# Four weight matrices by casting DMAs from GpSimd, in a fused recurrent-attention and FFN kernel

## What was changed

Wq, Wk, Wv and Wo no longer go through the ring. GpSimd issues one DMA for each of their tiles, from the f32 tensor in HBM into the bf16 tile in SBUF, and each tile has a semaphore of its own. The first waits for the first x tile, and from the seventh on each waits until the sixth before it has landed. The 24 tiles of Wq, Wk and Wv are issued at the head of the list of steps, among the statistics of x, and Wo's behind step ("qh", 1). The small tables, which SyncE issued behind Wv's last tile, are now issued by it once Wv's fourth tile has landed, ahead of the FFN matrix.

```diff
--- before.py
+++ after.py
@@ -122,8 +122,9 @@
 
 def make_steps():
 
-    s = [("xst", 0), ("xst", 1), ("xn", 0), ("xt", 0), ("xst", 2), ("xn", 1), ("xt", 1), ("xst", 3),
-         ("xn", 2), ("xn", 3)]
+    s = [("ld", WQ, 0), ("ld", WQ, 1), ("xst", 0), ("ld", WQ, 2), ("xst", 1), ("xn", 0), ("xt", 0),
+         ("ld", WQ, 3), ("xst", 2), ("xn", 1), ("xt", 1), ("xst", 3), ("xn", 2), ("xn", 3)]
+    s += [("ld", w, k) for w in (WQ, WK, WV) for k in range(4 if w == WQ else 0, 8)]
 
     s += [("st", WQ, 0, 0), ("st", WQ, 1, 0), ("xt", 2), ("st", WQ, 2, 0), ("st", WQ, 3, 0),
           ("xt", 3), ("st", WQ, 4, 0), ("st", WQ, 0, 1), ("st", WQ, 1, 1), ("st", WQ, 5, 0),
@@ -134,14 +135,15 @@
 
     s += [("small",), ("lp", 0), ("lp", 1), ("t1", 0), ("qh", 0), ("kvd", 0), ("s", 0, 0),
           ("V", 1, 0), ("lm", 0), ("lm", 1), ("s", 0, 1), ("kt", 0), ("V", 1, 1), ("gd", 0, 0),
-          ("qkv", 0), ("sv", 0), ("kvm", 0), ("ost", 0), ("kvd", 1), ("qh", 1), ("wf", 0, 0),
+          ("qkv", 0), ("sv", 0), ("kvm", 0), ("ost", 0), ("kvd", 1), ("qh", 1)]
+    s += [("ld", WO, k) for k in range(8)]
+    s += [("wf", 0, 0),
           ("wf", 0, 1), ("V", 1, 2), ("gd", 0, 1), ("wf", 1, 0), ("wf", 1, 1), ("V", 1, 3),
           ("s", 1, 0), ("no", 0), ("wf", 2, 0), ("wf", 2, 1), ("wf", 3, 0), ("wf", 3, 1), ("s", 1, 1),
           ("kt", 1), ("wf", 4, 0), ("wf", 4, 1), ("nt", 0), ("qkv", 1), ("sv", 1), ("kvm", 1),
           ("ost", 1), ("kvd", 2), ("qh", 2), ("wf", 5, 0), ("wf", 5, 1), ("y", 0), ("wf", 6, 0),
           ("wf", 6, 1), ("wf", 7, 0), ("wf", 7, 1), ("xst", 4), ("no", 1), ("xn", 4), ("F", 0, 0),
           ("xst", 5), ("F", 0, 1), ("xn", 5), ("F", 0, 2), ("F", 0, 3), ("xt", 4), ("xt", 5)]
-    s += [("cast", WO, k) for k in range(8)]
     s += block_steps(1, four("Q", 2) + four("K", 2) + four("O", 0) + four("F", 1) + four("V", 2))
     for b in range(2, NB - 1):
         s += block_steps(b, four("O", b - 1) + four("F", b) + four("Q", b + 1) + four("K", b + 1)
@@ -271,7 +273,7 @@
     s_kt = sem("k_transposed")
     s_nt = sem("o_transposed")
     s_xte = sem("xnt_stored")
-    s_cast = sem("w_cast")
+    s_cast = {(w, k): sem(f"w{w}_{k}_loaded") for w in (WQ, WK, WV, WO) for k in range(8)}
     s_sm = sem("small_cast")
     s_kv0 = sem("kv_zeroed")
     s_u = sem("unit_summed")
@@ -297,9 +299,8 @@
 
 
     LOADS = [("x", t) for t in range(4)]
-    LOADS += [("w", w, k) for w in (WQ, WK, WV, WF) for k in range(8)]
+    LOADS += [("w", WF, k) for k in range(8)]
     LOADS += [("x", 4), ("x", 5)]
-    LOADS += [("w", WO, k) for k in range(8)]
     for b in range(NB):
         LOADS += [("r", b, 0), ("r", b, 1)]
         if 2 * b + 7 < NTILE:
@@ -355,10 +356,11 @@
             return s_ua, 8 * "QKV".index(kind) + 4 * b + u + 1
         return EMPTIED[(kind, b, u)]
 
+
     CASTS = [(w, k) for w in (WQ, WK, WV, WO) for k in range(8)]
 
     def cast_done(w, k):
-        return s_cast, CASTS.index((w, k)) + 1
+        return s_cast[(w, k)], 16
 
     def sp_program(sp):
         sp.dma_start(out=IDB[:], in_=didb).then_inc(s_id, 16)
@@ -368,6 +370,13 @@
             n = RPOS[("r", b, h)]
             sp.dma_start(out=dy[b * 128:(b + 1) * 128, h * 1024:(h + 1) * 1024],
                          in_=RING[n % NRING][:]).then_inc(s_out[n % NRING], 16)
+
+        def src_of(e):
+            if e[0] == "x":
+                return dx[e[1] * 128:(e[1] + 1) * 128, :]
+            if e[0] == "r":
+                return dxt[e[1] * 128:(e[1] + 1) * 128, e[2] * 1024:(e[2] + 1) * 1024]
+            return dws[e[1]][e[2] * 128:(e[2] + 1) * 128, :]
 
         nout = [0] * NRING
         for n, e in enumerate(LOADS):
@@ -380,23 +389,16 @@
                     store(old[1], old[2])
                     nout[i] += 1
                     sp.wait_ge(s_out[i], 16 * nout[i])
-                elif old[1] == WF:
+                else:
                     sp.wait_ge(*EMPTIED[("wf", old[2], 1)])
-                else:
-                    sp.wait_ge(*cast_done(old[1], old[2]))
-            if e[0] == "x":
-                src = dx[e[1] * 128:(e[1] + 1) * 128, :]
-            elif e[0] == "r":
-                src = dxt[e[1] * 128:(e[1] + 1) * 128, e[2] * 1024:(e[2] + 1) * 1024]
-            else:
-                src = dws[e[1]][e[2] * 128:(e[2] + 1) * 128, :]
-            sp.dma_start(out=RING[i][:], in_=src).then_inc(s_ring[i], 16)
-            if e == ("w", WV, 7):
+            if e == ("w", WF, 0):
+                sp.wait_ge(*cast_done(WV, 3))
                 for dst, src in ((WG1L, dwg1), (WG2L, dwg2), (COLS, dcol), (DAUXL, ddaux),
                                  (UAUXL, duaux), (LUPL, dlup), (LDL, dldown)):
                     sp.dma_start(out=dst[:], in_=src).then_inc(s_c, 16)
                 for dst, src in ((MASKT, dmaskt), (LAMQB, dlamqb), (LAMKB, dlamkb), (LAMCB, dlamcb)):
                     sp.dma_start(out=dst[:], in_=src).then_inc(s_m, 16)
+            sp.dma_start(out=RING[i][:], in_=src_of(e)).then_inc(s_ring[i], 16)
         for e in LOADS[-NRING:]:
             if e[0] == "r" and e[1] < NB - 1:
                 store(e[1], e[2])
@@ -707,7 +709,8 @@
                 if kind == "F" and b == 0 and u == 0:
                     pe.wait_ge(*EMPTIED[("wf", 7, 1)])
                 if kind == "O" and b == 0 and u == 0:
-                    pe.wait_ge(*cast_done(WO, 7))
+                    for k in range(8):
+                        pe.wait_ge(*cast_done(WO, k))
                 if kind == "O" and u == 0:
                     pe.wait_ge(s_y, 2 * b + 2)
                 if kind == "Q" and u == 0:
@@ -803,18 +806,20 @@
                 mm.then_inc(s_kvm, 1)
 
     def pool_program(pool):
-        def cast(w, k):
-            pool.wait_ge(*loaded(("w", w, k)))
-            pool.tensor_copy(out=WS[w][:, k * 1024:(k + 1) * 1024],
-                             in_=slot(("w", w, k))[:]).then_inc(s_cast, 1)
-
         pool.memset(KVS[0][:], 0.0).then_inc(s_kv0, 1)
         pool.memset(EXPO[:], -0.5).then_inc(s_expo, 1)
         pool.wait_ge(s_expo, 1)
         for st in STEPS:
             kind = st[0]
-            if kind == "st" and st[3] == 0:
-                cast(st[1], st[2])
+            if kind == "ld":
+                w, k = st[1], st[2]
+                n = CASTS.index((w, k))
+                if n == 0:
+                    pool.wait_ge(*loaded(("x", 0)))
+                if n >= 6:
+                    pool.wait_ge(*cast_done(*CASTS[n - 6]))
+                pool.dma_start(out=WS[w][:, k * 1024:(k + 1) * 1024],
+                               in_=dws[w][k * 128:(k + 1) * 128, :]).then_inc(s_cast[(w, k)], 16)
             elif kind == "small":
                 pool.wait_ge(s_c, 7 * 16)
                 pool.tensor_copy(out=DAUXB[:], in_=DAUXL[:]).then_inc(s_sm, 1)
@@ -825,8 +830,6 @@
                                      in_=A(WG1L, 0, 0, [[64, 8], [1, 64]])).then_inc(s_sm, 1)
                 pool.tensor_copy(out=WG2[:], in_=WG2L[:]).then_inc(s_sm, 1)
                 pool.tensor_copy(out=UAUXB[:], in_=UAUXL[:]).then_inc(s_sm, 1)
-            elif kind == "cast":
-                cast(st[1], st[2])
             elif kind == "xst":
                 t = st[1]
                 pool.wait_ge(s_xmv, t + 1)
```

## The program it belongs to

```python
def layer(x, Wq, Wk, Wv, Wo, Wg1, Wg2, W, b, lora...):     # x: (8, 2048, 1024) f32
    xn = layernorm(x)
    q, k, v = silu(xn @ Wq), silu(xn @ Wk), silu(xn @ Wv)
    o = lightning_attn(q, k, v)          # 16 heads of 64, chunks of 128, decaying state kv
    o = layernorm(o) * gamma + beta
    s = (o * sigmoid(xn @ Wg1 @ Wg2)) @ Wo
    lilora = up_aux @ (lora_up @ (lora_down @ down_aux))
    g = silu(einsum('bsi,oi->bso', xn, W) + b + einsum('bsi,oi->bso', xn, lilora))
    return x + s * g
```

## Where the time went without the edit

| | |
|---|---|
| time before, median of 3 | 417.98 us (417.33 to 418.48) |
| the profiled execution's time, and the span of its slowest core | 419.44 us, 417.8 us |
| spans of the 8 cores | 411.5 to 417.8 us |
| TensorE (PE) busy | 368.0 us, 88% |
| GpSimd (POOL) busy | 162.3 us, 39% |
| VectorE (DVE), ScalarE (ACT) busy | 167.2 us, 182.1 us |
| DMA | 49.18 MB in 15985 packets, mean 118 GB/s |
| chain that ended last | PE 59%, DMA 11%, DVE 10%, issue 8%, POOL 5% |

### One profiled run, no edit

One profiled execution on the slowest core, in us unless ns is written; L12 is line 12 of the kernel. 1 busy time (PEld: TensorE's weight loads), 2 busy tenths in 40 slices (PEclk: granted clock), 3 DMA queues, 4 the chain that ended last, 5 costly groups with the idle time before them and its releaser, 6 DMA issues.

```text
span 417.8 us, 10444 instructions; the slowest of 8 cores (411.5 to 417.8 us)
## 1 busy us (share of the span) xinstructions
PE 368.0 (88%) x3900; PEld 283.8 (68%) x3900; DVE 167.2 (40%) x239; ACT 182.1 (44%) x365; POOL 162.3 (39%) x188
## 2 busy tenths in 40 slices
PE   0399957867999999899998999899989999999874
PEld 0278823336778768785887768785878578867764
DVE  3600002597246436531646144702744153514631
ACT  0313322423562472656164724564274715463360
POOL 1666635416655305440352117140554035211633
PEclk9999996977999999999999999999999999999998
DMA  7999997256851621610143003310230001000202
GB/s 189 322 318 327 317 321 243 102 155 202 251 204 53 170 83 54 202 53 0 52 136 121 0 2 142 115 51 2 76 126 3 0 33 72 3 0 2 102 25 80
DMA packets 15985, 49.18 MB, mean 118 GB/s; under 512 B 1962, under 2 KB 4138, under 8 KB 15936
## 3 DMA queue, kind: packets, MB, share of 16 engines
q1 hardware_dynamic: 15936, 48.51, 35.7%
HBM read 40.11 MB, written 8.39 MB: 116 GB/s over the span
## 4 chain that ended last, share of the span: by engine, by line
PE 59%; DMA 11%; DVE 10%; issue 8%; POOL 5%; ACT 5%; SPq 1%; DVEq 1%; ACTq 0%; POOLq 0%
PE pr L718 32%; PE pr L728 11%; PE pr L609 4%; DMA LDL<-ldownt 4%; DMA RING<-wk 3%; PE po L785 2%; DMA RING<-x 2%; PE pr L740 2%; PE ps L757 2%; POOL QH L862 2%; ACT ON L589 2%; DMA RING<-wq 2%; DVE BSX L423 2%; PE pr L682 1%; DVE SAB L473 1%
## 5 line engine op out<-in xcount | busy, mean ns | idle before, releaser
L881 POOL TENSOR_TENSOR RING<-RING,SG 128x512 f32<-128x512 f32 x28 | 35.8, 1280 | 105.6 <-DVE SG L508 103.3
L718 PE MATMUL pr<-XNT,WF 128*128 128x256 bf16 x512 | 59.3, 277 | 2.7 <-DVE WF L463 2.7
L473 DVE TENSOR_TENSOR SAB<-ps,MASKT 128x1024 bf16<-128x1024 f32 x32 | 39.1, 1223 | 55.8 <-PE ps L757 55.6
L718 PEld LDWEIGHTS pr<-XNT,WF 128*128 128x128 bf16 x512 | 50.1, 99 | 10.7 <-issue 4.2
L718 PE MATMUL pr<-YT,WO 128*128 128x256 bf16 x448 | 53.2, 273 | 0.3 <-DVE YT L496 0.3
L600 ACT ACTIVATE UN<-pr,HALF 128x128 bf16<-128x128 bf16 x128 | 46.4, 474 | 12.6 <-PE pr L609 12.6
L728 PE MATMUL pr<-WV,XNT 128*128 128x512 bf16 x224 | 50.6, 381 | 0.2 <-ACT TH L555 0.2
L718 PEld LDWEIGHTS pr<-YT,WO 128*128 128x128 bf16 x448 | 42.1, 98 | 7.2 <-issue 1.7
L496 DVE SCALAR_TENSOR_TENSOR YT<-TH,UN 128x1024 bf16<-128x1024 f32 x16 | 19.5, 1221 | 67.4 <-ACT UN L600 67.4
L718 PE MATMUL pr<-XNT,WQ 128*128 128x256 bf16 x384 | 45.1, 273 | 0.8 <-ACT XNT L527 0.8
L718 PE MATMUL pr<-XNT,WK 128*128 128x256 bf16 x384 | 44.5, 273 | 0.0
(11 more groups left out here) (92 smaller groups left out, 497.1 us busy)
## 6 DMA issues: line engine op xcount, KB each, us to landing
RING<-x SPq DMA_DIRECT2D x16, 512.0 KB, 6.9
RING<-xt SPq DMA_DIRECT2D x16, 512.0 KB, 4.4
y<-RING SPq DMA_DIRECT2D x14, 512.0 KB, 3.1
RING<-wq SPq DMA_DIRECT2D x8, 512.0 KB, 12.5
RING<-wk SPq DMA_DIRECT2D x8, 512.0 KB, 11.3
RING<-wv SPq DMA_DIRECT2D x8, 512.0 KB, 11.8
RING<-wt SPq DMA_DIRECT2D x8, 512.0 KB, 15.7
RING<-wo SPq DMA_DIRECT2D x8, 512.0 KB, 4.5
```

The costliest lines, as they stand in the source:

```text
L473: dve.tensor_tensor(out=SAB[:, w * 1024:(w + 1) * 1024], in0=PS[:], in1=MASKT[:, w * 1024:(w + 1) * 1024], op=ALU.mult).then_inc(s_mk, 1)
L718: mm = pe.matmul(bank(st)[:, j * 256:(j + 1) * 256], WS[w][:, k * 1024 + oc * 128:k * 1024 + (oc + 1) * 128], src[:, k * 256:(k + 1) * 256 ...
L881: pool.tensor_tensor(out=acc, in0=acc, in1=SG[n % 2][:], op=ALU.add).then_inc(s_res, 1)
```

## A guess before measuring

Fetching was taken to bound the kernel until about 65 us, TensorE's own work after. An earlier start (1.0) plus earlier tables (4.5) gave 5.5 us: 417.98 - 5.5 = 412.5 us, range 408.5 to 420 us.

## Measured

The kernel now needs 0.79% more time.

The changed kernel takes 421.62 us (median of 4, 421.34 to 421.81), the kernel before 418.23 us beside it: ratio 1.0079, 95% interval 1.0052 to 1.0106. It is 3.4 us slower, where 412.5 us was forecast. In some executions the cores of one die run at a lower granted clock and take up to 48 us longer; all times here are medians without those.

The account below looks back on a forecast made before the run.

Parts of the forecast that it names:

- bound by what it fetches until about 65 us: Before the first low-rank matmul: sixteen DMA engines full at 325 to 330 GB/s, TensorE idle 6.93 us for the small tables.
- The small tables land some 5 us earlier: Ahead of the low-rank matmuls: tables issued in their own queue beside Wv's last four tiles; 4.5 of 6.93 us idle gone.
- Wq's first product starts earlier, 1.0 us: At the start: Wq's first tile no longer waits for GpSimd's statistics of four x tiles; at most 2.3 us, 1.0 counted.
- The rival of the prediction: In the weight stream: casting transfers a third slower, 43 us in place of 32, time about 423 us; slower had chance 0.25.
- Behind that point nothing: Behind about 65 us: TensorE's own work sets the end, Wo's removed casts free only GpSimd; no gain expected.
- The clock behind the idle time: Just behind TensorE's idle time before the low-rank matmuls: a clock of 0.66, for which the prediction counted nothing.

## Looking back

### Why the prediction was wrong

**The main cause.** The changed kernel is 3.4 us slower (421.62 against 418.23 us) because its stream of weights is interrupted at 16 to 20 us. GpSimd issues the weight DMAs in the order of its own work, and Wq's fifth tile stands behind the statistics of the fourth x tile. The four tiles already issued ran out meanwhile, and the DMA engines moved 136 and 35 GB/s in two stretches of 2 us. With Wq's fifth and sixth tile issued between the statistics, and nothing else changed, those stretches had 171 and 156 GB/s and the kernel took 417.99 us, as the kernel before (ratio 0.9997, 0.9981 to 1.0013). With such a hole put into the kernel before, without any casting DMA, it took 421.86 us beside 419.2 (ratio 1.0069, 1.0046 to 1.0092): nearly the same loss. The prediction had no term for this.

That explains the loss of 3.4 us. The forecast was a gain of 5.5 us (1.0 for an earlier start, 4.5 for earlier tables), and even with the hole filled none of it came. The next paragraphs say which step of the prediction counted it wrongly.

**That the kernel is bound by what it fetches until about 65 us: right in the main**, and it should have governed the rest of the argument. It did not: the sum counted what each wait would give back, and not what the DMA engines have to move before that wait can end. The last 4.1 us ahead of the first low-rank matmul are GpSimd's conversion of the tables, in the kernel before, in the changed one and with the hole filled alike; neither the change nor any run shortened them.

**"The small tables land some 5 us earlier": the step that failed.** The prediction took the tables' issue beside Wv's last four tiles as a gain, and counted 4.5 us; no row stood behind the 5 us. They were in fact issued later (48.3 us, before 40.1, medians over the cores), because "Wv's fourth tile has landed" comes after "Wv's last tile has been issued", and they landed about 2 us later. But the late issue was not the cause. Issued 7 us earlier, the tables landed no sooner (GpSimd's first cast of them at 59.5 us both times), and TensorE's work on Wv ended 4 us later: 420.93 us. With the hole filled and the tables issued early it was 419.44 us beside 419.2 (ratio 1.0009). With the tables issued four tiles earlier in the kernel before, and nothing else changed, the time was 421.65 us, 3.8 us more than before. TensorE needs both, Wv and the tables, before it can go on, and both come from full DMA engines; their order shifts the idle time from one wait to the other (8.2 us ahead of the low-rank matmul, or 3.1 us there after a Wv stage that ends 3.8 us later) and does not bring the end forward. The 4.5 us counted here were worth nothing in any of these runs.

The Trainium skill, page "DMA: Bandwidth & Descriptors", section "SWDGE vs HWDGE vs iDMA", says that transfers written by GpSimd and those of the hardware generator feed different queues inside each DMA engine, and that the engine takes them in turn. The run with the early tables fits a shared engine: on its slowest core Wv's last two tiles were issued at 43.7 and 45.1 us, while SyncE was issuing the tables (42.0 to 45.4 us), and Wv's tiles took up to 14.1 us to land, where they took at most 9.7 us in the changed kernel. It does not show the turns themselves. A queue of its own gave the tables a share of the engines, and no bytes beyond it.

**"Wq's first product starts earlier, 1.0 us": a right cause at the wrong place.** It started 2.3 us earlier (16.1 against 18.4 us), but the streamed stages ended only 0.2 us earlier (56.7 against 56.9), since TensorE waited for later tiles. With the hole filled the stages did end 2 us earlier (54.9 us), but the first low-rank matmul came no earlier (61.5 us in both): the time won at the start became idle time before the tables (6.5 us there, 4.6 in the kernel before).

**The rival of the prediction**, a casting transfer that moves its f32 bytes a third slower, is not what happened, although the time did come out slower. (Its 43 us in place of 32 are a third more time; a rate a third lower would give 48.) With the hole filled the engines read 335 GB/s of f32 over 24 to 44 us (core median), against 333 before. What the prediction did not price is the work list of the issuing engine: it named GpSimd's issues as a cost to the statistics, and not the statistics as a cost to the issues.

**"Behind that point nothing": right within what was measured.** From FFN block 0's first matmul to the end the median core takes 321.2 us, before 321.5. With Wo alone put back into the ring the changed kernel took 420.81 us; the 0.8 us that this is below 421.62 are not clear of the scatter.

**What stays open.** Filling the hole moved the first low-rank matmul by 2.1 us and the time by 3.6 us (3.4 us by the ratios to the kernel before). Part of the gap can be scatter: the kernel with Wo back in the ring, which has the same hole, had that matmul 1.1 us later still. Over all executions compared, the median core's span moved by 2.6 us (417.4 to 414.9) and the slowest core's by 3.6. Why the slowest core gains more than the median one, and why the rate stays lower behind the hole, wasn't tried. The filled kernel with the tables in their old place, behind Wv's last tile, wasn't run either.

### What to carry to other kernels

Where a fetch phase has the DMA engines full, first add up the bytes that must land before the next stage can start; here reordering among them, a queue of their own and fewer bytes written into SBUF gave nothing, since as many bytes were read and the engines had no idle time to fill. The reordering even cost 3.8 us where the converting engine stood in order behind both. When DMAs move to an engine that also computes, read its work list as the schedule of the stream: enough transfers must be in flight to cover every wait that stands between two issues. Two issues moved a few steps ahead in that list were worth some 3.5 us here.

### What the runs showed of the hardware

- A casting DMA (128x1024 f32 to bf16, issued by GpSimd) takes 0.53 to 0.78 us of GpSimd's time (median 0.61 for Wq's tiles, 0.53 for Wk's and Wv's), against 1.04 us for the cast that it replaces. With up to six in flight it landed in 6.9 to 9.4 us (medians of Wq, Wk and Wv).
- Its rate goes by the f32 bytes read, not by the bf16 bytes written: 162 GB/s written in the changed kernel and 168 with the hole filled (24 to 44 us, medians over the cores), that is 324 and 335 read, where the f32 ring has 333 GB/s. The profile's GB/s shows the written bytes, so the halved number, at a DMA share of 1.07, is no slowdown.
- A hole in a full stream cost more than its own bytes: over the 20 us behind it the rate was 313 against 333 GB/s in the f32 ring, and 162 against 168 GB/s written by the casting DMAs. Why is not shown.
- The clock behind the idle time: in the 60 to 70 us stretch TensorE was granted 0.54 in the changed kernel's slowest core, after 8.15 us without work, against 0.66 after 6.93 us; that is, part of the stretch ran at 1.2 GHz in place of 2.4. The first eight matmuls of V there took 3.35 us of the chain, in the kernel before 2.13. The length of that one wait does not settle it: with the tables issued early it was 3.53 us, and the grant in the same stretch 0.67.
